# Third graph stage: three pipeline steps for a batch in place of six

**Trace summary.** The page is one execution under the profiler, slowest core; times in us unless marked ns, Lnnn a source line. Parts: engine busy times, 40 slices in busy tenths (PEclk is TensorE's granted clock), DMA queues, the critical chain, the costliest instruction groups (busy, mean ns, idle before and its releaser), DMA issues. The chain is left out here.

```text
span 1385.6 us, 16205 instructions
## 1 busy us (share of the span) xinstructions
PE 1057.2 (76%) x4163; PEld 726.8 (52%) x4163; DVE 859.9 (62%) x2434; ACT 733.9 (53%) x1381; POOL 486.1 (35%) x490
## 2 busy tenths in 40 slices
PE   1796578567999999991587888888899935388851
PEld 1574367223444444440466776677897824255531
DVE  7566778991111111111677775977887877499978
ACT  3686677002444444341244446877877746277754
POOL 1613600007554544405777710111212113144424
PEclk9998955557999999996788999999999965599975
DMA  4720012004555454843232200000000000132102
GB/s 192 255 109 1 0 55 67 2 0 127 140 133 141 133 141 128 122 109 115 81 110 80 52 14 1 0 1 0 2 1 1 1 3 1 31 84 76 53 33 91
DMA packets 67786, 93.05 MB, mean 67 GB/s; under 512 B 14256, under 2 KB 51648, under 8 KB 65920
## 3 DMA queue, kind: packets, MB, share of 16 engines
q1 hardware_dynamic: 56320, 67.01, 14.8%
q0 software_dynamic: 11392, 25.19, 9.0%
HBM read 65.16 MB, written 27.00 MB: 67 GB/s over the span
## 5 line engine op out<-in xcount | busy, mean ns | idle before, releaser
L854 POOL DMA_INDIRECT e_xt<-token_rows,slot_token x156 | 147.3, 944 | 270.0 <-POOLq L90 141.7
L870 ACT ACTIVATE e_hf<-bank,e_bias 128x512 f32<-128x512 f32 x156 | 106.7, 687 | 217.1 <-PE bank L933 217.1
L905 DVE TENSOR_SCALAR e_yf<-bank,e_bias 128x512 f32<-128x512 f32 x39 | 29.3, 751 | 248.6 <-PE bank L941 248.6
L1360 ACT ACTIVATE g_gates<-bank,lb 128x512 f32<-128x512 f32 (+1 forms) x252 | 141.5, 646 | 61.2 <-PE bank L260 56.7
L933 PE MATMUL bank<-e_xf,e_w 128*128 128x512 f32 x312 | 161.3, 600 | 0.9 <-DVE e_xf L898 0.9
L941 PE MATMUL bank<-e_hf,e_w 128*128 128x512 f32 x312 | 159.4, 593 | 0.4 <-ACT e_hf L870 0.4
L1035 POOL DMA_INDIRECT f_y<-slot_rows,pos x128 | 123.7, 967 | 39.0 <-issue 39.0
L1336 POOL CAST g_xsL<-HL 128x512 fp32r<-128x512 f32 (+1 forms) x56 | 48.8, 873 | 244.2 <-PE bank L260 176.2
L941 PEld LDWEIGHTS bank<-e_hf,e_w 128*128 128x128 f32 x312 | 59.1, 190 | 75.1 <-issue 72.2
L258 PE MATMUL bank<-g_xsH,lwL 128*128 128x512 f32 (+1 forms) x204 | 75.3, 369 | 19.9 <-ACT g_xsH L1369 18.1
L1708 POOL TENSOR_TENSOR i_wL<-i_raw,i_wH 128x512 fp32r<-128x512 f32 x32 | 52.6, 1645 | 78.3 <-DVE i_wH L1749 44.4
(11 more groups left out here) (342 smaller groups left out, 2852.2 us busy)
## 6 DMA issues: line engine op xcount, KB each, us to landing
e_w<-in_fw SPq DMA_DIRECT2D x39, 512.0 KB, 3.3
slot_rows<-e_yt SPq DMA_DIRECT2D x39, 256.0 KB, 3.9
split_parts<-b_parts SPq DMA_DIRECT2D x8, 1024.0 KB, 4.8
i_raw<-in_hw SPq DMA_DIRECT2D x64, 128.0 KB, 2.2
XT<-in_x_tm SPq DMA_DIRECT2D x4, 1024.0 KB, 7.9
b_raw<-in_tosplit SPq DMA_DIRECT2D x8, 512.0 KB, 5.8
token_rows<-d_xt SPq DMA_DIRECT2D x16, 256.0 KB, 2.3
out_x<-j_o SPq DMA_DIRECT2D x16, 256.0 KB, 2.0
```

What stands on the lines that cost most here:

```text
L854: pool.indirect_dma_start(out=xt[:, j % XR, k, :], out_offset=None, in_=xs, in_offset=bass.IndirectOffsetOnAxis(ap=res.slot_token[:, c:c + ...
L870: act.activation(hf[:, c % R, :], ps[c % R][:, :], ACT.Relu, bias=bias[:, j % WR, c % FJ:c % FJ + 1]).then_inc(hfd, 1)
L1360: ins = act.activation(gates[:, k % GR, gate, 0:w.n], ps[4 * u + gate][:, 0:w.n], ACT.Tanh if gate == 2 else ACT.Sigmoid, bias=res.lb[:, o ...
```

**Starting point.**

| | before |
|---|---|
| time, median of 3 runs | 1385.61 us (1385.37 to 1388.48) |
| the profiled execution's own time | 1387.38 us |
| its span | 1385.6 us |
| TensorE busy | 1057.2 us (76%) |
| VectorE busy | 859.9 us (62%) |
| ScalarE busy | 733.9 us (53%) |
| GpSimd busy | 486.1 us (35%) |
| the stage's window 637 to 842 us: TensorE, VectorE, ScalarE, GpSimd busy | 142.3, 131.8, 75.3, 128.5 us |
| granted TensorE clock, 637 to 680 / 680 to 760 / 760 to 811 / 811 to 842 us | 0.56 / 0.87 / 0.90 / 0.94 of full speed |

**Computes.**

```
x = x + ffn(layernorm(x))                    # x + p1*y1 + p2*y2, rows y gathered from the experts' output
z = layernorm(x)
h = relu(adj @ (z @ Wg0 + bg0))
h = relu(adj @ (h @ Wg1 + bg1))              # this stage ends here
for p in 1..4:                               # next stage
    h[every p-th row] = last state of an LSTM with weights Wih[p-1], Whh[p-1] over windows of p rows
```

**Modification.** All transfers that GpSimd issued ahead of the first gather stay, save the four of the small graph weights (`gH`, `gL`), which follow the gathers of batch 0. The LSTM weights follow the gathers of batch 15. TensorE's wait for the graph weights moves from the stage's start to `project_x` of batch 0. The lags and the order of parts change on TensorE, ScalarE and VectorE. With the new lags a batch goes through moments, `scale` and `x_hi`/`x_lo` in step t, through `aggregate_x`, `project_x`, `project_h` and their splits in step t + 1, and through `aggregate_z` and `out_hi`/`out_lo` in step t + 2. Buffers, semaphores and the instructions of each part are the same.

```diff
@@ gpsimd
             for i in range(2):
                 ...
-                pool.dma_start(gH[:, i, :], split[GRAPH + i, :, 0:P]).then_inc(gin, 16)
-                pool.dma_start(gL[:, i, :], split[GRAPH + i, :, PIECE:PIECE + P]).then_inc(gin, 16)
             for t in range(B):
-                if t in (4, 6, 8, 10):
-                    lstm_weights(t // 2 - 2)
                 if t >= YR:
                     pool.wait_ge(y2d, t - YR + 1)
                 for k in range(K):
                     ...
+                if t == 0:
+                    for i in range(2):
+                        pool.dma_start(gH[:, i, :], split[GRAPH + i, :, 0:P]).then_inc(gin, 16)
+                        pool.dma_start(gL[:, i, :], split[GRAPH + i, :, PIECE:PIECE + P]).then_inc(gin, 16)
+            for i in range(4):
+                lstm_weights(i)
@@ scalar
-            unrolled_pairs(B, [(z_hi, 5), (h_hi, 4), (scale, 2), (deviations, 1), (s_hi, 3), (x_hi, 2),
-                          (out_hi, 5)])
+            unrolled_pairs(B, [(s_hi, 1), (deviations, 0), (scale, 0), (out_hi, 2), (x_hi, 0), (h_hi, 1),
+                               (z_hi, 1)])
@@ vector
-            unrolled_pairs(B, [(z_sum, 5), (h_sum, 4), (z_lo, 5), (h_lo, 4), (scales, 2),
-                          (moments, 1), (s_lo, 3), (x_lo, 2), (out_lo, 5)])
+            unrolled_pairs(B, [(moments, 0), (scales, 0), (s_lo, 1), (out_lo, 2), (h_sum, 1), (x_lo, 0),
+                               (h_lo, 1), (z_sum, 1), (z_lo, 1)])
@@ tensor
             pe.wait_ge(ain, 64)
-            pe.wait_ge(gin, 64)
             def project_x(t, u):
+                if t == 0:
+                    pe.wait_ge(gin, 64)
-            unrolled_pairs(B, [(aggregate_x, 3), (aggregate_z, 5), (project_h, 4), (project_x, 3)])
+            unrolled_pairs(B, [(aggregate_x, 1), (aggregate_z, 2), (project_x, 1), (project_h, 1)])
```

**Predicted.** The prediction took VectorE's serial chain, 13.4 us a batch on average, as the bound: batch 1 at 656.6, batch 15 fourteen periods later at 844, plus 27.5 us, ending near 872 against 841; 31 us more, 1417 us, range 1403 to 1436.

**After the run.** Change in run time: +3.1%.

The kernel became slower: 1429.98 us median (1429.14 to 1430.84, 4 runs) against 1386.5 us (4 runs) for the kernel before. The ratio is 1.0312, 95% interval 1.0294 to 1.033, or 43.5 us more. The profiled execution's span is 1429.1 us.

A forecast was written before the change was run, and what follows sets the result against it.

The forecast's parts named there:

- The chain: In one step along VectorE, moments through project_h to z run serially: about 12.8 us a batch at TensorE's full clock.
- The gathers become waiters: On GpSimd, eight gathers take 10.0 us, below the 13.4 us step, so they wait and no longer set the pace.
- the clock's part: At TensorE's half clock, aggregating matmuls delay out_hi and project_h doubles: about 16.5 us a batch; average taken as 13.4.
- This step: At the stage's start, moments of batch 0 begin about 2.3 us earlier, at 646.6, and of batch 1 at 656.6.
- The run-out: Behind batch 15's moments, the rest of that step, one more step and the last aggregation take about 27.5 us.
- The strongest way to the other side: Chain stays under the gathers' 10.0 us, saving 7 us of loads and about 7 of run-out: 1371 us; faster 0.05.
- The whole move of the transfers: On GpSimd, weight loads and four small loads leave the front of gathers: about 7 us.

**Why the prediction was right in direction and range, and short by over a quarter in size.**

**The main cause: in three steps, chains over several engines close inside one step, and one step is longer than the eight gathers of a batch.** This was predicted, and it holds. The change made the time from one batch's moments to the next's 13.80 us where it was 10.53, which over 14 batches is 45.8 us; the run-out behind the last batch gave 2.4 us back, and 43.5 us were measured. The new orders alone, with all transfers where they were, took 1428.4 us against 1387.2. With the same matmuls and the same moved transfers, but z and out one step later and `aggregate_x` of a batch ahead of the previous batch's `project_h`, the kernel took 1381.9 us.

**The chain, as predicted.** The forecast followed one step along VectorE: moments and scales 4.4 us, then by way of `out_hi`, `h_sum`, `h_hi`, `h_lo`, `project_h` and z to 12.8 us at TensorE's full clock. The trace of the changed kernel shows the pieces, counted from the start of a step: moments and scales done at 4.4 us (729.06 to 733.43), `h_lo` at 9.2 us, z at 14.2 us with the slow `project_h`. With twelve unused matmuls added in every batch, which held TensorE's clock up, the steady period was 12.9 us. This chain, read from the durations of single rows and the lists of parts, came out within 0.1 us.

**The gathers become waiters.** The forecast said that the gathers, which set the pace before, would now wait. This holds: seven times GpSimd waited for VectorE, 24.3 us in all, and the moments of a steady step waited for no transfer.

**The size of the clock's part was too small: its price in a step was taken too high, the share of steps that pay it too low.** The forecast took an average period of 13.4 us, between 12.8 at full and 16.5 at half clock; it was 13.80. At half clock it had the aggregating matmuls delay `out_hi` as well. They did not: `out_hi` never waited for TensorE before the run-out, and no step was longer than 14.2 us. Only `project_h` stretched the step. TensorE waits 3.3 us for `h_lo` in nearly every batch, and at its end `project_h` runs at the lower level, 1.2 GHz, in ten of fourteen steps: 2.86 us in place of 1.60. So the lower clock cost a third of what was forecast for a step (1.3 against 3.7 us), and came in 10 of 14 steps, where 13.4 us means about one in six. That the average came so near is in part luck. The Trainium skill, page "TensorE: Matmul & The Clock Gate", section "Part 1: The HAM clock gate", says that recent activity of TensorE sets its clock, at 1.2 or 2.4 GHz; the trace agrees, with the 512-column matmuls starting 0.43 us apart behind the wait and 0.23 us apart later in the same row of matmuls. The term was 14 x 0.4, nearly 6 us short. The lower clock as a whole costs 13 us of the 43: with the unused matmuls in TensorE's gap the kernel took 1416.9 us.

**Batch 1 does not start earlier.** The forecast counted the four small graph weight loads as taken away from in front of the gathers. They were only moved, from ahead of batch 0's gathers to ahead of batch 1's: batch 0 starts at 646.3 (predicted 646.6) in place of 648.9, but batch 1 at 658.7 as before, and not at 656.6. This step failed, by 2.1 us.

**The run-out was sized too short.** From the moments of batch 15 to the stage's end I took 27.5 us; the last `out_hi` starts 31.4 us and ends 32.0 us behind them, and `out_lo` follows. This was 4.5 us. The last `aggregate_z` follows 2.2 us of idle time of TensorE and runs at the lower clock, its matmuls 0.63 us each where 0.39 is the full clock's: 5.5 us for the twelve in place of 2.8, which is 2.7 of the 4.5 us. The three misses, about 6 + 2 + 4.5 us, account for the 12.5 us between the 31 predicted and the 43.5 measured.

**The strongest way to the other side.** It was that the chain might stay under the gathers' 10.0 us, and give 1371 us. It did not in the changed kernel. With z and out one step later and `aggregate_x` moved ahead, where the engines kept up with the gathers, the kernel took 1381.9 us, not 1371: the period was 10.3 us and not 10.0, and the run-out was 31.4 us, only 2.4 shorter than before, where 7 were counted on. The 10.0 us fits the median gather of 0.94 us with 0.30 us of issue; the mean gather in the kernel before was 0.97 us, which makes 10.2 us for eight. The whole move of the transfers, counted as about 7 us, is worth 2.9 us by itself, as the gathers became longer by 3.3 us in all without the weight loads among them.

**What the prediction did not see.** It drew one loop, over VectorE. A second one, `h_lo`, `project_h`, `aggregate_x`, `s_hi`, square root, scales and back to `h_lo`, is nearly as long at the lower clock, 13.7 us where the first takes 14.2. It changed nothing in the forecast time, since the longer loop sets the period. But with z and out one step later, which cuts only the first loop, the kernel still took 1424.5 us. Only when `aggregate_x` was moved as well (1381.9 us), or the twelve unused matmuls held the clock up (1384.8 us), did the period come back to 10.3 and 10.6 us. In the last of these TensorE had no free time, so its own work of 10.5 us a batch is as good a bound there as the second loop. Which share of the 42.6 us that the move of `aggregate_x` gave is the order and which the clock, which rose with it from 0.80 and 0.76 to 0.94, is not shown. What remains open is why some gathers take up to 1.45 us in place of 0.94, with one gather after another and no wait.

**What to carry to other kernels.**

When a software pipeline is made shorter, follow one step around every engine's list and back to its start: each closed loop of parts has a length, the longest of them against the feeding transfers sets the period, and cutting one loop helps only down to the next. Saved run-out (here 2.4 us once) is small against a period that is paid for every batch (here 3.3 us times 14). Before operations are dropped or made faster, look at the order in which an in-order engine meets its own results: here one part moved by one place on TensorE, in a kernel with z a step later, was worth 42.6 us. The Trainium skill, page "Perfetto Trace Analysis", section "Optimizing DMA Performance", counts an issuing engine that is a solid row of transfer issues as one of the forms of being bound by transfers. The trace before agrees, with 128 gathers and eight weight loads in one row, and no more than 0.3 us of issue ahead of each gather. In that state a new order on the other engines can win little: the transfers moved alone gave 2.9 us, and the best of the new orders on top of it brought the gain to 5.7.

**What the runs showed of the hardware that I had not expected.**

Extra matmuls can make a kernel faster. Twelve unused ones in every batch, in time that TensorE had idle, held the granted clock at 0.99 to 1.00 and took 13 us off the changed kernel (1430.0 to 1416.9) and 39.6 us off the one with z a step later (1424.5 to 1384.8). The clock also rose without them, from 0.80 and 0.76 to 0.94 in the stage's two windows from 680 to 840 us, when `aggregate_x` was moved in the kernel with z a step later and TensorE's wait fell from 2.8 us to 1.9 us a step. So in these runs the loops through TensorE lengthened themselves: the wait lowered the clock, as filling it shows, and the lower clock stretched the matmuls in the loop.
